# Last state update of a scan left out, and rows of ones loaded by DMA instead of set by GpSimd

## The diff under test

The last chunk (c = 7) makes no state any more: its end decay on DVE and ACT, the decayed old state, the weighted rows, the copy of the turned keys, the turn and the state product on PE, and the sum are left out. The 3 rows of ones below both key stacks are loaded from a new input by one DMA each (3 x 8192 bf16, 48 KB), in the DMA queue behind the query stack of the same span; the eight memsets, and GpSimd's waits for them, are gone.

```diff
+            def ones_below(s):
+
+                if s:
+                    sp.wait_ge(y_full, NT)
+                sp.dma_start(g.kst[s][KROWS:KROWS + MROWS, :, :].rearrange("r h t -> r (h t)"),
+                             g.ones_rows.bitcast(BF16)).then_inc(stack_ones[s], 16)
...
                 stack_q(s)
+                ones_below(s)
                 if s:
                     store_max(0)
                 stack_k(s, 0)
...
-                if s:
-                    pool.wait_ge(stack_ones, cc + 1)
                 nc.gpsimd.tensor_tensor(g.ysq2[:, :, :], g.ysq[:, 0:2, :], g.ysq[:, 2:4, :], ALU.add).then_inc(ysq2_ready, 1)
...
-                        pool.memset(g.kst[0][KROWS:KROWS + MROWS, heads, :], 1.0).then_inc(stack_ones, 1)
...
-            pool.wait_ge(y_full, NT)
-            for f in range(TT):
-                if f == 0:
-                    pool.wait_ge(ln_rstd, 2 + len(LAST_TILES))
-                pool.memset(g.kst[1][KROWS:KROWS + MROWS, HG * f:HG * (f + 1), :], 1.0).then_inc(stack_ones, 1)
-            pool.wait_ge(stack_ones, 2 * TT)
             third_part(3)
...
             def decay_to_end(c):
 
+                if c == LAST_CHUNK:
+                    return
...
             def end_decay(c):
 
+                if c == LAST_CHUNK:
+                    return
...
             def decay_state(c):
 
+                if c == LAST_CHUNK:
+                    return
...
                 def state_rows(c):
 
+                    if c == LAST_CHUNK:
+                        return
...
-                    nc.vector.tensor_copy(g.btok[:, :], bank_g[:, 0:P]).then_inc(bg_read, 1)
-                    nc.vector.tensor_tensor(g.gm[:, :], bank_g[:, P:2 * P], g.upper[:, :], ALU.mult).then_inc(bg_read, 1)
+                    if c < LAST_CHUNK:
+                        nc.vector.tensor_copy(g.btok[:, :], bank_g[:, 0:P]).then_inc(bg_read, 1)
+                    nc.vector.tensor_tensor(g.gm[:, :], bank_g[:, P:2 * P], g.upper[:, :], ALU.mult).then_inc(
+                        bg_read, 1 if c < LAST_CHUNK else 2)
...
-                    dve.wait_ge(s_full, c + 1)
-                    dve.wait_ge(sdec_ready, c + 1)
-                    if c >= 2:
-                        dve.wait_ge(y_full, c - 1)
-                    nc.vector.tensor_tensor(g.state[:, c % 2, :], g.sdec[:, :], bank_s[:, :], ALU.add).then_inc(state_ready, 1)
+                    if c < LAST_CHUNK:
+                        dve.wait_ge(s_full, c + 1)
+                        dve.wait_ge(sdec_ready, c + 1)
+                        if c >= 2:
+                            dve.wait_ge(y_full, c - 1)
+                        nc.vector.tensor_tensor(g.state[:, c % 2, :], g.sdec[:, :], bank_s[:, :], ALU.add).then_inc(state_ready, 1)
...
-                turn(bank_g[:, 0:P], g.xs[:, NZ, cols])
+                if c < LAST_CHUNK:
+                    turn(bank_g[:, 0:P], g.xs[:, NZ, cols])
...
-                    pe.wait_ge(xw_ready, c + 1)
-                    pe.wait_ge(bg_read, 2 * c + 1)
                     if c:
                         pe.wait_ge(state_ready, c)
-                    nc.tensor.matmul(bank_s[:, :], g.btok[:, :], g.xw[:, :], start=True, stop=True).then_inc(s_full, 1)
+                    if c < LAST_CHUNK:
+                        pe.wait_ge(xw_ready, c + 1)
+                        pe.wait_ge(bg_read, 2 * c + 1)
+                        nc.tensor.matmul(bank_s[:, :], g.btok[:, :], g.xw[:, :], start=True, stop=True).then_inc(s_full, 1)
...
-                pe.wait_ge(stack_ones, TT * (1 + T))
+                pe.wait_ge(stack_ones[0], 16)
+                if T:
+                    pe.wait_ge(stack_ones[1], 16)
```

More of the change, by code:

```diff
@@ L192 @@
     + [("look", 0, 6), ("look", 0, 7), ("split", 0, 0), ("k", 1, 2), ("max", 1, 0)])
+LAST_CHUNK = NT - 1
 NO_TILE = ("second", "v", "max")
 def build(nc, u, W_in, conv_w, conv_b, dt_bias, A_log, D_param, norm_w, W_out0, w_gate_up, w_proj,
-          W_qkv, b_qk, b_v, W_out1, b_out1, w_ffn, b_ffn, gamma, beta, own, unseen1, unseen2, out):
+          W_qkv, b_qk, b_v, W_out1, b_out1, w_ffn, b_ffn, gamma, beta, own, unseen1, unseen2, ones_rows, out):
     with ExitStack() as ctx:
@@ L628, in one_sequence @@
     xqT_ready, xgf_ready, xghi_ready, xglo_ready = sem("xqT_ready"), sem("xgf_ready"), sem("xghi_ready"), sem("xglo_ready")
-    stack_ones = sem("stack_ones")
+    stack_ones = [sem(f"stack_ones{s}") for s in range(SPANS)]
     q_loaded = [sem(f"q_loaded{s}") for s in range(SPANS)]
@@ L848, in _ @@
                     inverse_root(s + 1, slice(0, TT), g.vss, g.rss, yss_var, yss_rstd)
-            pool.wait_ge(stack_ones, TT)
             filled(pool, ("proj", SPANS - 1, TT - 1))
@@ L2077 @@
         args[name] = nc.dram_tensor(f"in_{name}", shape, _mybir.dt.from_np(a.dtype), kind="ExternalInput").ap()
-    for name, shape in (("own", (P, QB)), ("unseen1", (P, SPAN)), ("unseen2", (P, QB))):
+    for name, shape in (("own", (P, QB)), ("unseen1", (P, SPAN)), ("unseen2", (P, QB)), ("ones_rows", (MROWS, AH * SPAN // 2))):
         args[name] = nc.dram_tensor(f"in_{name}", shape, F32, kind="ExternalInput").ap()
@@ L2086, in places @@
         key = _np.arange(SPAN)
-        return {"in_own": (key[:P, None] == token[None, :QB]).astype(_np.float32),
+        return {"in_ones_rows": _np.full((MROWS, AH * SPAN // 2), 0x3F803F80, _np.uint32).view(_np.float32),
+                "in_own": (key[:P, None] == token[None, :QB]).astype(_np.float32),
                 "in_unseen1": _np.where(key[None, :] <= token[:, None], 0.0, NEG).astype(_np.float32),
```

## What the kernel has to compute

```python
# the scan: the state after a chunk is read only by the chunks after it
states = jnp.einsum('bcln,bhcl,bclhp->bchpn', Bm, decay_states, x)
...
new_states = jnp.einsum('bhzc,bchpn->bzhpn', decay_chunk, states)
states, final_state = (new_states[:, :-1], new_states[:, -1])
Y_off = jnp.einsum('bcln,bchpn,bhcl->bclhp', Cm, states, out_decay)
return ((Y_diag + Y_off).reshape(b, L, h, p), final_state)   # the caller reads only the first
...
# the attention
scores = jnp.einsum('bqhe,bkhe->bhqk', q, k) * scale
scores = jnp.where(causal[None, None], scores, -jnp.inf)
attn = jax.nn.softmax(scores, axis=-1)
```

## The kernel as it stood

| | |
|---|---|
| time, median of 3 runs | 286.72 us (284.48 to 291.08) |
| profiled execution, its own time | 285.28 us |
| its span, slowest core (core 2) | 283.5 us |
| spans of all cores | 275.2 to 283.5 us |
| granted TensorE clock, medians of the dies | 0.851 and 0.935 |
| PE busy | 242.9 us (86%) |
| DVE busy | 214.0 us (75%) |
| ACT busy | 167.0 us (59%) |
| POOL busy | 63.7 us (22%), 8 memsets of ones 14.4 us of it |
| DMA | 16.99 MB, mean 60 GB/s |

### Profiler output for the unedited kernel

How to read it: one execution, slowest core, us unless ns; L and a number is a source line. 1 busy time by engine, 2 the same in 40 slices (tenths; PEclk the granted TensorE clock), 3 DMA queues, 4 the chain that set the end, 5 groups by cost and what they waited for, 6 DMA issues and landing times. The chain is left out here.

```text
span 283.5 us, 4938 instructions; the slowest of 8 cores (275.2 to 283.5 us)
## 1 busy us (share of the span) xinstructions
PE 242.9 (86%) x1712; PEld 147.6 (52%) x1712; DVE 214.0 (75%) x454; ACT 167.0 (59%) x322; POOL 63.7 (22%) x74
## 2 busy tenths in 40 slices
PE   0448779668989999999997979999988889989994
PEld 0323335223545567884343855878864445555662
DVE  2568999985999999897269999994768865887001
ACT  1769987839899982442798797400245322334661
POOL 4004170001110025421011406644594000000000
PEclk9999798686888888888888888888899955999998
DMA  7999650200002102020000021198002890000000
GB/s 181 302 293 305 81 148 1 76 0 0 0 0 76 49 28 77 0 74 2 0 0 1 3 74 31 43 124 86 0 0 57 127 99 2 4 0 3 21 3 21
DMA packets 12923, 16.99 MB, mean 60 GB/s; under 512 B 2850, under 2 KB 10850, under 8 KB 12642
## 3 DMA queue, kind: packets, MB, share of 16 engines
q1 hardware_dynamic: 12898, 16.67, 26.1%
HBM read 12.41 MB, written 0.29 MB: 45 GB/s over the span
## 5 line engine op out<-in xcount | busy, mean ns | idle before, releaser
L1663 PE MATMUL mm<-xnT,win 128*128 128x512 f32 x80 | 42.5, 685 | 0.0
L1685 PE MATMUL mm<-xparts,wguT 128*128 128x512 f16 x128 | 36.7, 458 | 5.5 <-DVE h L1515 2.7
L1685 PEld LDWEIGHTS mm<-xparts,wguT 128*128 128x128 bf16 x128 | 14.3, 113 | 26.8 <-issue 23.5
L1663 PEld LDWEIGHTS mm<-xnT,win 128*128 128x128 f32 x80 | 17.3, 221 | 20.2 <-issue 19.3
L1317 DVE CUSTOM_DVE_ANT_0 hacc<-mm,mask 128x512 bf16<-128x512 f32 x30 | 19.7, 688 | 7.2 <-PE mm L1749 7.2
L906 ACT ACTIVATE arena_b<-arena_b,dtok 128x128 f32<-128x128 f32 x64 | 20.8, 387 | 3.1 <-DVE dtok L1412 3.1
L793 POOL TENSOR_TENSOR hacc<-hacc,hsq 128x512 f32<-128x512 f32 x6 | 7.8, 1292 | 55.9 <-ACT hsq L1091 44.6
L1515 DVE TENSOR_TENSOR h<-hsil,mm 128x512 f32<-128x512 f32 x16 | 10.8, 683 | 12.3 <-ACT hsil L1098 8.2
L1735 PE MATMUL mm<-wo,arena_b 128*128 128x256 f32 x64 | 18.2, 442 | 0.0
L1697 PE MATMUL mm<-wpT,arena_c 128*128 128x256 bf16 x128 | 17.9, 305 | 0.0
L805 POOL TENSOR_TENSOR arena_d<-arena_d 128x256 f32<-128x256 f32 x7 | 6.6, 950 | 48.9 <-ACT arena_d L1113 48.9
(11 more groups left out here) (252 smaller groups left out, 581.8 us busy)
## 6 DMA issues: line engine op xcount, KB each, us to landing
arena_b<-acum_d SPq DMA_DIRECT2D x8, 512.0 KB, 4.1
arena_c<-in_w_gate_up SPq DMA_DIRECT2D x2, 1024.0 KB, 8.9
arena_a<-arena_a SPq DMA_DIRECT2D x12, 128.0 KB, 5.0
arena_b<-arena_a SPq DMA_DIRECT2D x12, 128.0 KB, 5.9
win<-in_W_in SPq DMA_DIRECT2D x1, 1312.0 KB, 15.6
x<-in_u SPq DMA_DIRECT2D x2, 512.0 KB, 10.1
arena_a<-in_w_proj SPq DMA_DIRECT2D x1, 1024.0 KB, 15.0
wqkvT<-in_W_qkv SPq DMA_DIRECT2D x1, 768.0 KB, 8.4
```

The lines of the kernel that those rows point to most:

```text
L1663: last = nc.tensor.matmul(bank_of(tile)[0:cols, :], g.win[:, k, c0:c0 + cols], g.xnT[:, k, :], start=(k == 0), stop=(k == KD - 1))
L1685: last = nc.tensor.matmul(bank_of(tile), g.wguT[:, k, col:col + P], part[:, k, :], start=(k == 0 and part is g.xhi), stop=(k == KD - 1 and ...
```

## On the chip

Change in run time: -3.1%.

| | before | changed |
|---|---|---|
| first comparison, median | 285.60 us (283.95 to 291.08, 4 runs) | 276.72 us (275.60 to 280.04, 4 runs) |
| second comparison, median | 286.88 us (280.24 to 289.46, 17 runs) | 281.95 us (274.31 to 285.65, 8 runs) |

The first comparison gives a ratio of 0.9687, 95% interval 0.9626 to 0.9747: faster, by 8.9 us of the medians. The second, on another occasion, gives 0.9793, interval 0.9585 to 1.0001, unclear, and 4.9 us. The two differ because cores often run at a granted TensorE clock of 0.81 from about 42 us to 202 us, which makes them longer whatever the kernel. At the first comparison four of eight cores did in the one run of before whose cores are recorded, and cores of one run in five of the changed kernel.

A forecast was written before the change was run, and what follows sets the result against it. The prediction took TensorE to bound the kernel in the second span's last chunk. From 286.7 us it subtracted 1.05 us for the state product and 1.6 us for the memset's hold, giving 284.0 us, range 280.0 to 287.5.

The forecast's parts named there:

- TensorE bounds the kernel in the last chunk; the state product's 1.05 us go, VectorE's work lies beside it.: Second span's last chunk: TensorE's pieces follow almost without gaps; dropping the state product saves 1.05 us, VectorE's work nothing.
- The mask product: Last chunk: VectorE's product, awaited by the next TensorE work, ends at 185.00 us, so TensorE can go on at once.
- The memset holds the last normalisation; 1.6 us go.: Second key stack's ones: first memset holds VectorE's last normalisation, 2.04 us instead of 0.41; without it 1.6 us go.
- the sum: Whole kernel: 286.7 - 1.05 - 1.6 = 284.0 us, 0.9% less.
- The new DMAs cost nothing.: DMA queue: the second 48 KB load fits 2.5 us of slack, counted 0; the first lands long before the looks.
- The danger named: Three 16 KB rows spread badly, delaying key stacks and second store of the maximum by another 5.75 us: 289.8 us, slower.

## Review

### Why the prediction was wrong

It forecast 284.0 us, a gain of 2.65 us, with a range down to 280.0; measured were 276.72 us and a ratio of 0.9687 (0.9626 to 0.9747). The direction was right. Below, a full-clock core is one whose mean granted TensorE clock was at least 0.91; a core at 0.81 ran at 0.81 of the full clock from about 42 us to 202 us.

The main cause of the gain is GpSimd's first memset of ones under the second key stack. It began together with VectorE's last normalisation, which then took 2.03 us instead of 0.41, and TensorE, left standing for 1.46 us, fell to 1.2 GHz afterwards (granted clock 0.53 from 200 to 207 us). From that normalisation to the last key product a full-clock core took 13.6 us before and 9.3 us after: 1.6 us are the hold, 2.7 us the half clock. With the memsets kept but begun after the normalisation, the stretch took 9.3 us as well; with one memset put back into the changed kernel it took 10.9 to 12.2 us; and with that memset and six products that nothing reads, which kept TensorE busy, it took 10.9 us at full clock on all eight cores. The second cause is the work for the last chunk's state, by the trace VectorE's 1.9 us of it: 51.3 to 51.9 us became 49.6 to 49.9 us from the second span's first FFN product to the last chunk's outputs. Together some 6.2 us, against 6.0 us in the mean time of a full-clock core (277.3 to 271.3).

The Trainium skill, "SBUF — State Buffer", section "SBUF: two separate sides", says that GpSimd and a VectorE instruction in a two-port mode exclude each other from a shared pair of ports for a whole instruction. By that rule, the trace agrees: the normalisation ended at 198.52 us and the first memset, begun at 196.58 us and 1.8 us long, at 198.4 us. The normalisation's own start stands at 196.49 us, 0.09 us ahead of the memset's, so the records do not show why VectorE was the one that waited.

Step by step:

- "TensorE bounds the kernel in the last chunk; the state product's 1.05 us go, VectorE's work lies beside it." This step failed. It was read on the slowest core, which ran at 0.81 of the clock there. There it is about right: 54.2 us became 53.0 with the state alone left out, 1.2 us less. On full-clock cores TensorE waited 1.3 to 2.3 us for VectorE behind the state product, and VectorE's work, which the prediction put at nothing, is what counted: with the state alone left out the stretch became 1.2 to 2.3 us shorter there (51.3 to 51.9 us before, 49.6 to 50.1 after). The kernel's own profile had such cores on its second die. The mask product was not the last thing that TensorE waited for either: that is the VectorE work behind it which empties `bank_y`, done at 184.92 + 1.12 = 186.04 us on the slowest core.
- "The memset holds the last normalisation; 1.6 us go." The hold and its size were right: 2.03 us became 0.41. On cores at 0.81 the stretch behind it went from 10.9 us to 9.3 to 9.8 us with the memsets gone or begun later.
- This step failed too: the sum put at nothing what follows TensorE's pause. Missing was the half-clock stretch that followed TensorE's pause, 2.7 us on the four full-clock cores of the profile of before. The slowest core, the only one read, had none (10.9 us in the stretch). The Trainium skill, "TensorE: Matmul & The Clock Gate", section "Part 1: The HAM clock gate (the "warmup" mystery)", has 1.2 GHz for an idle array and 2.4 GHz for a busy one; the run with TensorE kept busy agrees.
- "The new DMAs cost nothing." Right: 0.46 us of issue in the queue's slack, and the second store of the maximum took 5.73 us on the chain, against 5.75 before. The danger named, three long rows delaying it, did not come.
- The size: of 8.9 us in the first comparison about 6 belong to the change. The rest, nearly 3 us, goes with the number of cores at 0.81, which the prediction left as it was in its starting time of 286.7 us: one run in five of the changed kernel had any, and the times of before (283.95 us and more) all lie above the three that it reached later with none (280.24 to 282.14 us). With the changed kernel run again, six of its eight runs and 14 of 17 of before had such cores, and the gain was 4.9 us. A core at 0.81 became 3.5 us shorter in the mean (284.1 to 280.6), of which the two stretches explain 2.3, near the forecast of 2.65; the rest of it is not explained. The stretches at 0.81 begin at about 42 us, in front of every instruction that the change touches. What decides how many there are is open.

The two single changes do not add up. The state alone left out won 4.0 us on full-clock cores and the rows of ones by DMA alone 4.4, the change 6.0: both take from the same half-clock stretch, which with the state left out was absent or shorter in three of four full-clock cores although the memset still held VectorE. Why its length varies was not isolated.

### What to carry to other kernels

Read the stretch of a change on a core of each clock, not on the slowest core alone: here that core was bound by TensorE where the others waited for VectorE. A filler on GpSimd must not start together with a VectorE instruction that can be held and that TensorE waits for; making it wait one instruction longer won the same stretch as replacing it. Price a short pause of TensorE with the half clock behind it: a pause of 1.5 us cost up to 2.7 us more.

### What the runs showed of the hardware

- A memset of 3 partitions by 2048 elements held a VectorE tensor_scalar from memory to memory for its whole length (2.03 against 0.41 us). VectorE's products of two tensors were not held by the same memset: 1.22 us at 177.72 us, beside a memset from 177.64 to 179.44 us, and 1.22 or 1.23 us in five of the six other uses of the instruction on this core. The sixth, at 167.85 us, took 1.47 us beside a GpSimd product of 128x128 that reads memory (167.65 to 168.25 us); beside a GpSimd product of 128x4 (from 108.61 us) it took 1.23 us. The Trainium skill, "SBUF — State Buffer", section "SBUF: two separate sides", has a two-input VectorE instruction contend only with a GpSimd instruction that reads; for the memset the trace agrees.
- The same pause of 1.5 us at the same place was followed by no half-clock stretch, a short one or a long one (10.9, 12.1 and 13.6 us for the same work) on cores of one execution, that of the kernel with the state alone left out. On two cores at 0.81 of that run a pause of 0.9 to 1.0 us was followed by a short one (12.0 us), and in the kernel before pauses of 0.9 to 1.3 us on four such cores by none.
- The granted clock of 0.81 came and went by pairs of neighbouring cores (in one run cores 2 and 3 alone), from about 42 to 202 us.
